# Taking the first 128 steps of a state-space recurrence as matrix sums instead of a scan, in a decoder-layer kernel on eight cores

## The chip, the cores and the metric

The kernel runs on one Trainium2 chip, as one program on 8 cores. Batch entries are four, and each is shared by two cores: core 2b computes output rows 0 to 127 of entry b, core 2b+1 rows 128 to 255. The cores exchange nothing. The metric is the device time of the slowest core in microseconds (us). A core has five engines that run their own instruction streams and wait for each other through semaphores: TensorE (PE) for matrix products, VectorE (DVE), ScalarE (ACT), GpSimd (POOL), and SyncE (SP), which here only starts DMA transfers.

## The reference

One decoder layer on x of 4 x 256 x 256: a delta-rule linear attention, then a selective state-space branch gated by the attention's result, then a mixture of experts, with layer norms between. Only the state-space branch changes. Cut to what matters:

```python
u       = silu(conv(in_proj_w @ ctx) + conv_b)            # 256 channels x 256 steps
dt_lo, Bm, Cm = split(x_proj_w @ u)                       # 8, 16 and 16 rows
delta   = softplus(dt_proj_w @ dt_lo + dt_proj_b)
A       = -exp(A_log)                                     # 256 channels x 16 states
def step(state, (d_t, B_t, C_t, u_t)):                    # over 256 steps
    state = state * exp(d_t * A) + (d_t * u_t) * B_t      # 256 x 16
    y_t   = sum over the 16 states of state * C_t
```

A core needs y only for its own 128 steps, but the state that enters them depends on all steps before. The core with the first half gets zeros for the context of the 128 steps ahead of its own.

## The kernel before

The 256 channels lie on the 128 partitions in two halves (e = 0, 1). The state branch walks the 16 states in pairs, eight rounds (NIT = 8, NS = 2):

- ScalarE, `decays` (L879): decay = exp(delta * A), four instructions of 255 elements a round.
- GpSimd, `inputs` (L453): the product of du = delta * u with the broadcast rows B, 2 states x 2 halves x 256 steps = 1024 elements a round.
- VectorE, `scan` (L1077): one scan instruction over the 1024 elements, then `add_states` (L1083): times C, only the own 128 steps.
- TensorE, `sum_states` (L590): adds the pair's states into one bank with the identity as weights. GpSimd's round i waits for the sum of round i - 4, since four buffers go round.

The rows B and C reach all partitions through DRAM: ScalarE writes `rows`, SP stores them to `scr_x` and reads them back broadcast in eight transfers (3.1 MB written to SBUF in all), after which SP starts the loads of b1, b2 and the two parts of w2 for the experts. delta comes from `dt_all` (L580), ScalarE's softplus and three GpSimd instructions (L512 to L514).

The attention runs beside it. After a triangular solve on VectorE (line L1109 to L1130) TensorE has a long stream of small products, 32x32 weights each: UW, GQ, H, the recurrence S1 to S14, base and O (all through line L607, operation names in the planner). Each float32 matmul is two passes in the trace, and each pass comes with a weight load, so a product is four instructions. The last of the O products is followed by ScalarE's squares (L946), TensorE's ms (L724), ScalarE's logarithm and exponential (L950, L952), VectorE's `on`, TensorE's `wo` (L732), and then the layer norm, the gate `z`, and the transposition yT (L739), from which the expert part starts.

The order on each engine isn't written by hand: the class `Plan` plays a list of operations with estimated durations, and each engine's stream is the order in which they start in that play. Its estimates include a delay for the fetch of TensorE's instructions (BLOCK, FETCH). Into TensorE's stream `keep_awake` (L600) puts matmuls on zeros ahead of some operations, by the table FILL: 38 of them stand ahead of UW0, 9 ahead of wo, 26 ahead of yT. They read a tile of zeros and write a bank that nobody reads.

Of the kernel before, what the change touches and what calls it, by code (L numbers as in the profile page):

```python
# [60 lines left out]
NH = 4  # L61
NBC = 4
BCS = DS // NBC


WIDTHS = dict(ident=P, blk=P, eye16=C, mask_p=C, bias=6, head_mask=HT, head_minus=HT, head_eye=HT * C, convw=2 * DC, convb=2,
              dtb=2, alog=2 * DS, dskip=2, onorm=1, own=2)
# [5 lines left out]
RTD = 96  # L73

# [101 lines left out]
def attention(op, eye, conv):  # L176

    k = op("pe", "k", 0, 1.9, takes=["k"], ins=8)
# [9 lines left out]
    tile_k = op("act", "tile_k", 0, 1.3, [kn])  # L188
# [9 lines left out]
    for w in range(4):  # L198
        p = op("pe", f"P{w}", 0, 1.1, [p, qn], takes=[f"P{w}"], ins=64)
        d = op("dve", f"P{w}", 0, .55, [p, d, beta])  # L200
        a = op("act", f"P{w}", 0, .8, [d, a], frees=[f"P{w}"])
# [3 lines left out]
    tile_t = op("act", "tile_t", 0, 1.3, [s])  # L205
# [9 lines left out]
    for c in range(2):  # L215
        uw.append(parts(f"UW{c}", PARTS, .5, [tile_t, a, vt, *uw], [f"UW{c}"], 16))
    for c in range(2):
        w_.append(op("dve", f"UW{c}", 0, .7, [uw[c], *w_]))
        u_.append(op("act", f"UW{c}", 0, .4, [w_[c], *u_], frees=[f"UW{c}"]))
        p = parts(f"GQ{c}", PARTS, .55, [w_[c], *gq], [f"GQ{c}"], 16)  # L220
        gq.append(op("dve", f"GQ{c}", 0, 1.3, [p], frees=[f"GQ{c}"]))
        h_.append(parts(f"H{c}", PARTS, .6, [u_[c], *h_], [f"H{c}"], 16))
    tile_u = op("act", "tile_u", 0, 1.3, [u_[1]])
    s = op("act", "H0", 0, .2, [h_[0]])
    tile_s, base, o = [], [], []
    for c in range(1, NREC + 1):
# [18 lines left out]
def work():  # L245
# [1142 lines left out]
```

## Time and profile before

| | us |
|---|---|
| median of 3 runs | 163.34 (163.22 to 164.02) |
| the profiled execution | 162.17 |
| its span (first to last instruction, slowest core, core 4) | 160.4 |
| spans of the eight cores | 157.0 to 160.4 |

| engine | busy us | share of the span |
|---|---|---|
| TensorE, matmul | 112.0 | 70% |
| TensorE, weight load | 76.8 | 48% |
| VectorE | 81.7 | 51% |
| ScalarE | 51.5 | 32% |
| GpSimd | 33.1 | 21% |

How to read it: busy shares are averages over stages with different limits, and no engine is near full. The chain of work that ended last gives 42% of the span to TensorE, 25% to "issue" (time in which an engine waited for nothing that the profile shows), 17% to VectorE, 6% to GpSimd, 5% to DMA. The clock that TensorE was granted reads 0.9 or more up to about 44 us (but for a dip between 20 and 32 us), 0.5 from 48 to 96 us, and mostly 0.9 or more after 112 us, in parts of 2.4 GHz.

### The profile page before, as it was taken

The numbers are of one execution on the slowest core, as the hardware profiler recorded it, in microseconds if no ns is written. First come the engines' busy times: TensorE is split into PE (matmuls) and PEld (weight loads), VectorE is DVE, ScalarE is ACT, GpSimd is POOL, SyncE is SP. The second block draws the span as 40 slices with busy tenths as digits, with TensorE's granted clock in tenths as the row PEclk, the third lists the DMA queues.
The fourth block names the chain that finished last, engine by engine and source line by source line (L and its number), as shares of the span: only waits on it lengthen the run. The fifth ranks groups of instructions, "written<-read, shape, count | busy, mean of one in ns | idle before, by whom it ended". The sixth has DMA issues, their size and how long they took to land.

```text
span 160.4 us, 4616 instructions; the slowest of 8 cores (157.0 to 160.4 us)
## 1 busy us (share of the span) xinstructions
PE 112.0 (70%) x2055; PEld 76.8 (48%) x2055; DVE 81.7 (51%) x140; ACT 51.5 (32%) x114; POOL 33.1 (21%) x23
## 2 busy tenths in 40 slices
PE   7949919999723104082666669826999999999970
PEld 2536618544523104061565656522574465778850
DVE  0282327999369932923084000999347468733111
ACT  3007973674473000057043412243302110211300
POOL 0000000005999800018000006950002100000001
PEclk9999985899985555555555555895699999999998
DMA  5999930009689998991000000000000000000000
GB/s 148 254 282 317 339 113 4 2 12 120 101 244 263 135 236 223 323 325 60 4 8 4 4 4 4 0 4 0 0 0 0 0 0 0 4 0 2 0 0 33
DMA packets 8654, 14.32 MB, mean 89 GB/s; under 512 B 641, under 2 KB 6331, under 8 KB 8507
## 3 DMA queue, kind: packets, MB, share of 16 engines
q1 hardware_dynamic: 8203, 13.66, 31.5%
q10 hardware_dynamic: 432, 0.38, 0.9%
q8 instruction: 16, 0.26, 0.7%
q14 instruction: 3, 0.02, 0.1%
HBM read 13.87 MB, written 0.16 MB: 87 GB/s over the span
## 4 chain that ended last, share of the span: by engine, by line
PE 42%; issue 25%; DVE 17%; POOL 6%; DMA 5%; ACT 2%; SPq 1%; POOLq 0%; DVEq 0%; ACTq 0%
PE bank L607 15%; PE bank L790 7%; PE bank L600 6%; DMA qvb<-in_qvb 5%; POOL hst_all L453 5%; PE bank L590 4%; PE bank L768 3%; DVE two L1116 2%; PE bank L622 2%; DVE hst_all L1077 1%; DVE two L1109 1%; PE bank L638 1%; PE bank L779 1%; DVE tt L1110 1%; PE bank L732 1%
## 5 line engine op out<-in xcount | busy, mean ns | idle before, releaser
L1077 DVE TENSOR_TENSOR_SCAN hst_all<-decay,hst_all 128x1024 f32<-128x1024 f32 x8 | 24.5, 3068 | 18.6 <-POOL hst_all L453 14.0
L453 POOL TENSOR_TENSOR hst_all<-du,bc_b 128x1024 f32<-128x1024 f32 x8 | 24.8, 3129 | 38.0 <-PE bank L590 37.9
L600 PE MATMUL bank<-zeros 128*128 128x512 bf16 x115 | 29.1, 408 | 1.2 <-DVE zeros L1262 1.2
L607 PE MATMUL bank<-vkp,tiles 32*32 32x32 f32 (+1 forms) x768 | 13.3, 215 | 13.5 <-issue 12.5
L600 PEld LDWEIGHTS bank<-zeros 128*128 128x128 bf16 x115 | 11.7, 103 | 15.4 <-issue 3.2
L607 PEld LDWEIGHTS bank<-vkp,tiles 32*32 32x32 f32 x768 | 11.8, 137 | 14.7 <-issue 13.1
L590 PE MATMUL bank<-hst_all,const 128*128 128x256 f32 x32 | 13.3, 565 | 4.7 <-DVE hst_all L1083 4.7
L879 ACT ACTIVATE decay<-delta,neg_a 128x255 f32<-128x255 f32 x32 | 13.4, 495 | 5.3 <-DVE hst_all L1077 4.0
L607 PE MATMUL bank<-k_uv,tiles 32*32 32x16 f32 x240 | 5.1, 210 | 13.8 <-issue 13.8
L590 PEld LDWEIGHTS bank<-hst_all,const 128*128 128x128 f32 x32 | 8.2, 275 | 8.1 <-DVE hst_all L1083 6.7
L768 PE MATMUL bank<-w,x3T 128*128 128x352 f32 x36 | 11.8, 464 | 0.0
L790 PE MATMUL bank<-w,hst_all 128*128 128x256 f32 (+1 forms) x50 | 11.6, 381 | 0.1
L607 PEld LDWEIGHTS bank<-k_uv,tiles 32*32 32x32 f32 x240 | 4.5, 150 | 14.1 <-issue 14.1
L522 POOL TENSOR_SCALAR ln_r<-ln_mv 128x1 f32<-128x1 f32 (+1 forms) x3 | 0.7, 222 | 48.5 <-DVEq L1040 48.5
L790 PEld LDWEIGHTS bank<-w,hst_all 128*128 128x128 f32 (+1 forms) x50 | 9.4, 190 | 2.1 <-ACT hst_all L994 0.4
L607 PE MATMUL bank<-qke,tiles 32*32 32x48 f32 (+1 forms) x496 | 7.6, 211 | 3.7 <-issue 3.7
L1083 DVE TENSOR_TENSOR hst_all<-hst_all,bc_c 128x512 f32<-128x512 f32 x8 | 9.1, 1154 | 0.4 <-DVE qke L1192 0.2
L607 PEld LDWEIGHTS bank<-qke,tiles 32*32 32x32 f32 x496 | 6.9, 125 | 4.9 <-issue 4.5
L622 PE MATMUL bank<-xk,qvb 128*128 128x256 f32 x24 | 7.6, 474 | 2.1 <-DMA qvb<-in_qvb 2.1
L512 POOL TENSOR_TENSOR sp_w<-sp_w,sp_z 128x512 f32<-128x512 f32 x1 | 1.3, 1266 | 37.2 <-ACT sp_w L868 37.2
L607 PE MATMUL bank<-v_silu,tiles 32*32 32x16 f32 x224 | 6.5, 213 | 3.4 <-issue 3.3
L994 ACT ACTIVATE hst_all<-bank 128x512 f32<-128x512 f32 (+1 forms) x7 | 3.9, 551 | 14.2 <-PE bank L779 13.8
(137 smaller groups left out, 138.4 us busy)
## 6 DMA issues: line engine op xcount, KB each, us to landing
w<-in_w SPq DMA_DIRECT2D x3, 1056.0 KB, 16.0
bc_b<-scr_x SPq DMA_DIRECT2D x4, 512.0 KB, 11.6
w<-in_w SPq DMA_DIRECT2D x1, 1664.0 KB, 24.0
b<-in_b SPq DMA_DIRECT2D x1, 1584.0 KB, 22.4
w<-in_w SPq DMA_DIRECT2D x1, 1536.0 KB, 29.2
bc_c<-scr_x SPq DMA_DIRECT2D x4, 256.0 KB, 12.4
qvb<-in_qvb SPq DMA_DIRECT2D x1, 768.0 KB, 8.7
late<-in_late SPq DMA_DIRECT2D x1, 528.0 KB, 10.6
```

The source lines that it names most:

```text
L453: return engine.tensor_tensor(h, du[:, :, :].unsqueeze(1).broadcast_to([P, NS, 2, L]), bc_b[:, NS * i:NS * i + NS, :].unsqueeze(2).broadca ...
L590: mm = pe.matmul(o[:, 0:2 * OWN].rearrange("p (e t) -> p e t", e=2), ident, hst[i % NH][:, n, :, L - OWN:L], start=(i == 0 and n == 0), st ...
L600: pe.matmul(bank[IDLE_BANK][:, 0:IDLE_N], zeros[:, 0:P], zeros[:, :], start=True, stop=True)
L607: mm = pe.matmul(o[r, at], w.rearrange("p g n -> p (g n)"), moving[r], start=start, stop=stop, skip_group_check=True)
L622: mm = pe.matmul(to, w, xT[:, kt, :], start=(kt == 0), stop=(kt == KT - 1))
L768: mm = pe.matmul(o[:, 0:FB], x3T[:, kt, :], w1[:, kt, FB * j:FB * j + FB], start=(kt == 0), stop=(kt == KT - 1))
L790: pe.matmul(o[:, 0:D], hT[r, f, :], w2[r, f, :], start=(f == 0), stop=False)
L879: act.activation(decay[i % 2][:, n, e, 1:L], delta[:, e, 1:L], ACT.Exp, scale=neg_a[:, e, NS * i + n:NS * i + n + 1]).then_inc(s_decay, 1)
L994: signal(act.activation(flat(hT[0:r, f_, :]), take(key)[0:r, 0:P * (f_.stop - f_.start)], ACT.Copy), s_hT, which + 1, key)
L1077: dve.tensor_tensor_scan(h, flat(decay[i % 2][:, :, :, :]), h, 0.0, ALU.mult, ALU.add).then_inc(s_scan, 1)
L1083: dve.tensor_tensor(h, h, bc_c[:, NS * i:NS * i + NS, :].unsqueeze(2).broadcast_to([P, NS, 2, OWN]), ALU.mult).then_inc(s_hc, 1)
L1116: note(dve.tensor_tensor(two[c][:, :].rearrange("p (s t r) -> p s t r", s=HC, t=HC), left[:, c, :, :].unsqueeze(2).broadcast_to([P, HC, HC ...
```

## The change

The state that enters the own 128 steps is computed as a sum: state = sum over the first 128 steps s of B_s * delta_s * u_s * exp(A * (sum of delta over the later steps)). For this, steps lie on partitions. What is new:

- `diagonals` on GpSimd: two instructions of 128 x 2048 that write 16 diagonal matrices of A per half (into the tile w2, before the expert weights are loaded there).
- `dt_all` now gives delta for the first 128 steps with steps on partitions and for the own 128 with channels on partitions; the bias is a ninth row of the matmul. `u_columns` transposes u of the first steps, and two matmuls give B with steps on partitions.
- `later_sums` (cum): two matmuls with a triangular matrix give the sums over later steps.
- Eight times: `exponents` (X) on TensorE, 128 x 512 for four states of one half; `carried_decays` (expX) on ScalarE; `carried_products` (zmul) on VectorE, 512 elements; `carried` (st) on TensorE, four matmuls with a 128x128 weight load and one column each.
- `first_states` (h0) on VectorE puts the 32 columns in front of each scan segment. Scans, products with B and C and decays then cover 129 or 128 steps instead of 256; all eight rounds have their own buffer.
- The broadcast transfers of B halve to 2.1 MB in all. b1 is loaded over tiles that are free by then (two waits for long finished work). The two w2 transfers wait for the last expX (`s_ex`).
- The planner's numbers: matmul passes are now counted one by one (BLOCK 128), the "else" advance is 0.

The core of the diff (the rest is in the same manner):

```diff
-BLOCK, FETCH = 256, 3.75
-AHEAD = {"ssm": 0.0, "else": 20.0}
+BLOCK, FETCH = 128, 3.75
+AHEAD = {"ssm": 0.0, "else": 0.0}
...
+    cum = op("pe", "cum", 0, .5, [du], takes=["cum"], ins=4)
+    cum = op("act", "cum", 0, .4, [cum], frees=["cum"])
+    for x in range(2 * NXQ):
+        q = op("pe", "X", x, .95, [cum, diag, ex.get(x - 3)], takes=[f"X{x}"], ins=2)
+        ex[x] = op("act", "expX", x, .62, [q, st.get(x - 2)], frees=[f"X{x}"])
+        zm[x] = op("dve", "zmul", x, .62, [ex[x], dut])
+        st[x] = op("pe", "st", x, 1.0, [zm[x], st.get(x - 1)], takes=["st"] * (x == 0), ins=16)
+    h0 = op("dve", "h0", 0, .2, [st[2 * NXQ - 1]], frees=["st"])
...
             def load_weights():
+                sp.wait_ge(s_conv, 1)
+                sp.wait_ge(s_v, 1)
                 sp.dma_start(b1[:, :], b1_d.partition_broadcast(P)).then_inc(s_b1, 16)
                 sp.dma_start(b2[:, :], b2_d).then_inc(s_b2, 16)
+                sp.wait_ge(s_ex, 2 * NXQ)
                 for j in range(2):
...
+                pool.tensor_tensor(diag_a[:, e, :, :], ident.unsqueeze(1).broadcast_to([P, DS, P]),
+                                   neg_a[:, e, :].unsqueeze(2).broadcast_to([P, DS, P]), ALU.mult).then_inc(s_diag, 1)
...
+            def later_sums():
+                pe.wait_ge(s_tri, 16)
+                pe.wait_ge(s_delta, 1)
+                o = fill("cum")
+                for e in range(2):
+                    mm = pe.matmul(o[:, P * e:P * e + P], delta_t[:, P * e:P * e + P], tri[:, :], start=True, stop=True)
+            def exponents(x):
+                e, q = divmod(x, NXQ)
+                pe.wait_ge(s_diag, e + 1)
+                pe.wait_ge(s_cum, 1)
+                o = fill(f"X{x}")
+                filled(f"X{x}", pe.matmul(o[:, :], cum[:, e, :], diag_a[:, e, NQ * q:NQ * q + NQ, :], start=True, stop=True))
+            def carried(x):
+                e, q = divmod(x, NXQ)
+                o = fill("st") if x == 0 else bank[turns["st"][0]]
+                pe.wait_ge(s_bt, 1)
+                pe.wait_ge(s_zx, x + 1)
+                for k in range(NQ):
+                    n = NQ * q + k
+                    mm = pe.matmul(o[:, 2 * n + e:2 * n + e + 1], z_x[x % 2][:, k, :], b_t[:, n:n + 1], start=True, stop=True)
...
             def scan(i):
                 dve.wait_ge(s_decay, 2 * NS * (i + 1))
-                if i in POOL_DBU:
-                    dve.wait_ge(s_dbu, sum(k <= i for k in POOL_DBU))
-                h = flat(hst[i % NH])
+                dve.wait_ge(s_dbu, i + 1)
+                dve.wait_ge(s_h0, 1)
+                h = flat(hst[i])
                 dve.tensor_tensor_scan(h, flat(decay[i % 2][:, :, :, :]), h, 0.0, ALU.mult, ALU.add).then_inc(s_scan, 1)
```

The first place is TensorE during the solve. Before (L580 is dt, L600 the matmuls on zeros, L607 with vkp the first UW products):

```order
L572 MATMUL bank<-u,xproj 104x256 x2
L600 MATMUL bank<-zeros 128x512 x8
L580 MATMUL bank<-dtlo,dtproj 128x256 x2
L600 MATMUL bank<-zeros 128x512 x38
L607 MATMUL bank<-vkp,tiles 32x32 x160
```

and after (L637 with tri is cum, L675 the zeros, L682 the products, L646 an X):

```order
L618 MATMUL bank<-const,u 128x128 x2
L675 MATMUL bank<-zeros 128x512 x8
L626 MATMUL bank<-dtproj,dtlo 128x256
L628 MATMUL bank<-dtlo,dtproj 128x128 x2
L637 MATMUL bank<-tri,delta 128x128 x2
L675 MATMUL bank<-zeros 128x512 x38
L682 MATMUL bank<-vkp,tiles 32x32 x64
L646 MATMUL bank<-w,cum 128x512
L682 MATMUL bank<-vkp,tiles 32x32 x64
```

cum now stands between dt and the 38 matmuls on zeros, and it waits for delta from GpSimd.

The second place is the end of the product stream on TensorE. Before (L590 the sums of the state rounds, L724 ms, L732 wo, L739 yT):

```order
L590 MATMUL bank<-hst_all,const 128x256 x2
L607 MATMUL bank<-v_silu,tiles 32x16 x8
L590 MATMUL bank<-hst_all,const 128x256 x4
L607 MATMUL bank<-qke,tiles 32x16 x64
L590 MATMUL bank<-hst_all,const 128x256 x4
L600 MATMUL bank<-zeros 128x512 x2
L724 MATMUL bank<-sq_k,const 128x512
L590 MATMUL bank<-hst_all,const 128x256 x2
L600 MATMUL bank<-zeros 128x512 x9
L732 MATMUL bank<-late,sq_q 128x256 x4
L590 MATMUL bank<-hst_all,const 128x256 x2
L600 MATMUL bank<-zeros 128x512 x26
```

and after (L656 an st, L667 the sums, L799 ms, L807 wo):

```order
L656 MATMUL bank<-b_t,z_x 128x1 x4
L682 MATMUL bank<-qke,tiles 32x16 x92
L667 MATMUL bank<-hst_all,const 128x256 x4
L675 MATMUL bank<-zeros 128x512 x2
L799 MATMUL bank<-sq_k,const 128x512
L667 MATMUL bank<-hst_all,const 128x256 x8
L675 MATMUL bank<-zeros 128x512 x9
L807 MATMUL bank<-late,sq_q 128x256 x4
L667 MATMUL bank<-hst_all,const 128x256 x4
L675 MATMUL bank<-zeros 128x512 x26
```

All sixteen sum matmuls now stand behind the products, eight of them between ms and wo.

The third place is ScalarE from the end of the stream. Before (L946 the squares, L879 a round of decays, L950 and L952 the logarithm and exponential of ms, L982 z):

```order
L946 ACTIVATE sq_k<-bank 128x512
L947 ACTIVATE sq_q<-bank 128x512
L879 ACTIVATE decay<-delta,neg_a 128x255 x4
L950 ACTIVATE k_uv<-bank,const 128x512
L952 ACTIVATE k_uv<-k_uv 128x512
L953 ACT_TABLE_LOAD
L982 ACTIVATE z<-z 128x256
```

and after (L1036, L969, L1040, L1042, L1079 are the same in turn):

```order
L969 ACTIVATE decay<-delta,neg_a 128x128 x12
L1036 ACTIVATE sq_k<-bank 128x512
L1037 ACTIVATE sq_q<-bank 128x512
L969 ACTIVATE decay<-delta,neg_a 128x128 x4
L1040 ACTIVATE k_uv<-bank,const 128x512
L1042 ACTIVATE k_uv<-k_uv 128x512
L1043 ACT_TABLE_LOAD
L969 ACT_TABLE_LOAD
L969 ACTIVATE decay<-delta,neg_a 128x128 x8
L1079 ACT_TABLE_LOAD
L1079 ACTIVATE z<-z 128x256
```

The last two rounds of decays moved behind a table load for z, and the table is loaded back for them.

## Rows read from the trace of the kernel before

**Rows 1.** The cores (us from first to last instruction, mean granted clock).
```profile
core 4: 160.4 us, clock 0.784
```

**Rows 2.** Chain of waits, 41 to 70 us (start us, us, what).
```profile
45.19 5.73 issue
...
52.85 9.32 issue
...
64.09 4.53 issue
```

**Rows 3.** Windows in the stream (us, busy per engine (count), PEclk, DMA share, GB/s).
```profile
50.90:62.20 11.30, 1.97 (x130) 1.86 (x131) 6.68 (x2) 1.37 (x4) 4.53 (x2) 0.50 0.98 187
62.20:68.60 6.40, 1.89 (x126) 1.78 (x126) 4.67 (x6) 0.00 (x0) 0.00 (x0) 0.50 0.95 299
68.60:76.00 7.40, 4.21 (x130) 3.21 (x132) 2.29 (x1) 5.26 (x14) 4.16 (x1) 0.50 0.54 190
76.00:95.00 19.00, 11.97 (x717) 11.07 (x720) 5.28 (x7) 5.71 (x20) 0.00 (x0) 0.50 0.02 5
```

**Rows 4.** Page, part 3, instruction queue (packets, MB, share).
```profile
q8 instruction: 16, 0.26, 0.7%
```

**Rows 5.** Timeline of TensorE (start, us, line, operation, count, idle before).
```profile
12.35 1.02 PE L638 MATMUL bank<-sq_k,const 128*128 128x512 f32 x2
...
33.04 8.38 PE L600 MATMUL bank<-zeros 128*128 128x512 bf16 x38
42.35 2.83 PE L607 MATMUL bank<-vkp,tiles 32*32 32x32 f32 x226 [0.94 <-ACT tiles L885]
...
101.34 1.26 PE L607 MATMUL bank<-qke,tiles 32*32 32x16 f32 x128
...
108.83 1.91 PE L724 MATMUL bank<-sq_k,const 128*128 128x512 f32 x2
112.06 2.08 PE L590 MATMUL bank<-hst_all,const 128*128 128x256 f32 x4 [1.31 <-DVE hst_all L1083]
...
124.58 0.38 PE L739 MATMUL bank<-const,y 128*128 128x128 f32 x2
```

**Rows 6.** Windows where TensorE's clock falls or rises.
```profile
29.00:30.00 1.00, 1.00 (x5) 0.78 (x4) 0.93 (x3) 0.69 (x2) 0.00 (x0) 0.69 0.00 0
45.20:50.90 5.70, 0.00 (x0) 0.00 (x0) 4.60 (x2) 2.37 (x7) 5.70 (x3) 0.63 0.84 244
...
101.00:102.50 1.50, 1.50 (x129) 1.16 (x128) 1.50 (x1) 0.00 (x0) 1.50 (x2) 0.90 0.00 0
```

**Rows 7.** Timeline of GpSimd.
```profile
41.02 1.27 POOL L514 TENSOR_TENSOR delta<-delta,sp_l 128x512 f32<-128x512 f32 x1
```

**Rows 8.** Line L453 on GpSimd (ns min, median, max).
```profile
L453 POOL TENSOR_TENSOR hst_all<-du,bc_b x8: 2348/2574/4345, 43.7 to 102.2; 128x1024 f32<-128x1024 f32 x8
```

**Rows 9.** Chain of waits, four short matmul passes late in the program.
```profile
128.96 0.46 PE bank L753 x4
```

**Rows 10.** Page, part 6, DMA issues (count, KB each, us to landing).
```profile
w<-in_w SPq DMA_DIRECT2D x1, 1664.0 KB, 24.0
...
w<-in_w SPq DMA_DIRECT2D x1, 1536.0 KB, 29.2
```

**Rows 11.** Timeline of ScalarE.
```profile
69.51 1.69 ACT L879 ACTIVATE decay<-delta,neg_a 128x255 f32<-128x255 f32 x4
...
110.78 0.69 ACT L950 ACTIVATE k_uv<-bank,const 128x512 f32<-128x512 f32 x1 [4.70 <-PE bank L724]
...
112.23 1.28 ACT L953 ACT_TABLE_LOAD   x1
```

**Rows 12.** Timeline of VectorE.
```profile
9.66 2.69 DVE L1056 SCALAR_TENSOR_TENSOR u<-bank,const,u 128x255 f32<-128x255 f32 x6
...
43.94 0.69 DVE L1181 TENSOR_TENSOR tiles<-bank,const 128x512 f32<-128x512 f32 x1 [2.45 <-PE bank L607]
...
65.26 2.28 DVE L1077 TENSOR_TENSOR_SCAN hst_all<-decay,hst_all 128x1024 f32<-128x1024 f32 x1
```

More of the change, by code:

```diff
@@ L73 @@
 RTD = 96
+DTK = DR + 1
 HOP = 0.15
-BLOCK, FETCH = 256, 3.75
-SSM = ("decay", "dbu", "scan", "add", "sum", "bc")
-AHEAD = {"ssm": 0.0, "else": 20.0}
-POOL_DBU = range(0, NIT)
+BLOCK, FETCH = 128, 3.75
+SSM = ("decay", "dbu", "scan", "add", "sum", "bc", "X", "expX", "zmul", "st", "h0")
+AHEAD = {"ssm": 0.0, "else": 0.0}
 IDLE_BANK, IDLE_N = 7, 512
@@ L176, in attention @@
 def attention(op, eye, conv):
+    records, pair = 2 * NT, .12
     k = op("pe", "k", 0, 1.9, takes=["k"], ins=8)
@@ L336, in decoder_layer @@
         w2 = sb("w2", [P, FT, D])
+        diag_a = w2[:, 0:2 * DS // 2, :].rearrange("p f d -> p (f d)").rearrange("p (e n k) -> p e n k", e=2, n=DS)
         u = sb("u", [P, 2, L])
-        rows = sb("rows", [2 * DS, L])
+        rows = sb("rows", [2 * DS, OWN])
         dtlo = sb("dtlo", [P, L])
+        b_t = sb("b_t", [P, DS])
         neg_a = sb("neg_a", [P, 2, DS])
-        delta = sb("delta", [P, 2, L])
-        du = sb("du", [P, 2, L])
+        delta = sb("delta", [P, 2 * L])
+        du = sb("du", [P, 2, OWN])
+        du_t = sb("du_t", [P, DI])
+        cum = sb("cum", [P, 2, P])
+        z_x = [sb(f"z_x{i}", [P, NQ, P]) for i in range(2)]
         sp_z = sb("sp_z", [P, 2 * L])
@@ L385, in flat @@
             return t.rearrange(f"p {' '.join(names)} -> p ({' '.join(names)})")
-        hst = [hst_all[:, i, :, :, :] for i in range(NH)]
+        hst = [hst_all[:, NS * i:NS * i + NS, :, :] for i in range(NIT)]
+        delta_t = delta[:, 0:DI]
+        delta_own = delta[:, DI:2 * DI].rearrange("p (e t) -> p e t", e=2)
         def col(name):
@@ L541, in _ @@
                     rstd(2, 1)
+                elif name == "diag":
+                    diagonals(which)
                 elif name == "dt":
@@ L803, in _ @@
                     state_rows()
+                elif name == "uT":
+                    u_columns()
+                elif name == "cum":
+                    later_sums()
+                elif name == "X":
+                    exponents(which)
+                elif name == "st":
+                    carried(which)
                 elif name == "dt":
@@ L1267, in _ @@
                     conv()
-                elif name == "dbu":
-                    inputs(which)
+                elif name == "duT":
+                    carried_inputs()
+                elif name == "zmul":
+                    carried_products(which)
+                elif name == "h0":
+                    first_states()
                 elif name == "scan":
@@ L1364 @@
     shared = {k: np.ascontiguousarray(a) for k, a in shared.items()}
-    names = ("xk", "ctx", "const", "qvb", "xproj", "dtproj", "late", "router", "b1", "b2", "w1", "w2")
+    names = ("xk", "ctx", "const", "qvb", "xproj", "dtproj", "tri", "late", "router", "b1", "b2", "w1", "w2")
     in_maps = []
```

195 lines of the change are left out of this document (118 added, 77 removed).

## The prediction

> **What bounds the kernel now.** The sum is made on core 4, span 160.4 us [rows 1]; the execution took 162.17 us, 1.2 below the median of 163.34, so I add the difference to the median.
>
> I read the chain of waits first. Between 42 and 69 us it shows hardly any work, only "issue": gaps of 5.73, 9.32 and 4.53 us [rows 2] in which TensorE waits for no engine. The windows tell what kind of gap this is. About 126 matmul passes run in 1.9 us, then nothing; a pass has a weight load beside it, so that is some 252 instructions. The instruction queue moved 16 packets, 0.26 MB, 16 KB each [rows 4], by which one packet is about one such stretch of instructions. So TensorE runs dry at the end of each block and waits for the next one. The distance between blocks is 11.3, 6.4 and 7.4 us while the transfers for the state branch and the experts run (DMA share 0.98, 0.95, 0.54), and once they are through it is 19 us for 717 passes, 3.35 us for 126 [rows 3]. Since 226 passes ran at once from 42.35 [rows 5], after 9 us in which little was needed, only about the next block is fetched ahead.
>
> The product stream thus sets the end from 42.35 to 102.60 us (E, its last O product [rows 5]), 60.25 us, and from E to yT at 124.58 it is 22.0 us more, in which the late state rounds stand in the way. Everything after yT stays as it is. VectorE's scans are mostly beside the stream, so halving them (2.28 us for 1024 elements [rows 12]) is by itself worth little.
>
> **Term 1: the start of the stream.** Before, the 38 matmuls on zeros ran from 33.04 for 8.38 us, under the solve, and UW0 followed at 42.35 [rows 5]. Now cum stands ahead of them and waits for delta, which GpSimd has at 41.02 + 1.27 = 42.3 [rows 7]. ScalarE's softplus now has two instructions fewer but starts a little later, so I take 42.2. Behind cum are queued all 38 zeros, then UW0, thus the whole stream; VectorE and ScalarE wait for UW0. TensorE has stood still since about 33.5, and with such a gap its clock falls (0.63 over 45.2 to 50.9 without work, 0.50 after it [rows 6, 3]). It comes back some time after work is unbroken: after work began at 23.5 it reads 0.69 in 29 to 30, and 0.90 in 101 to 102.5 [rows 6]. cum is four passes of 128 columns, by half the four passes of 256 at the low clock (2.08 [rows 5]) about 1 us. A zero matmul costs 8.38/38 = 0.22 us at the high clock, twice that at the low. Bounds: high clock throughout, 42.2 + 0.5 + 8.3 = 51.0; low throughout, 42.2 + 1 + 16.6 = 59.8. I take the clock back about 4.5 us after cum starts: 42.2 + 1 + 3.5 us for 8 zeros + 30 x 0.22 = 53.3, near the low end, since unbroken matmuls are what brought it back. Term: **+10.9 us** (+8.7 to +17.5). Nothing hides it.
>
> **Term 2: the stream itself.** By the order there are 1552 passes from UW0 to the last O product, against 1488 before: 8 sum matmuls (16 passes, and 8 more of them) leave it, eight X (16 passes) and 32 one-column matmuls (64) come in. What is gained is the load: the broadcasts start at 35 us and shrink by a third, b1 follows, and both are nearly through by 53 us. So the distances of 11.3, 6.4 and 7.4 us become about 3.5 each. Walked by blocks:
>
> - The first boundary at which a fetch is waited for is some 210 passes after UW0. The block behind it is asked for about 1 us after UW0 and comes 3.5 us later: 57.8.
> - The next eight blocks hold seven X and six st. At the high clock a block's engine time is 126 products at 2.83/226 = 0.0125 us, 1.6, plus X 1.02 (512 columns [rows 5]), plus an st of eight passes, twice the 0.46 us of four short ones [rows 9], 0.92: 3.5 us, as long as the fetch. At the low clock it is 1.9 + 1.91 + 1.84 = 5.6 us. Both ends are open, because the stream held the low clock when it had gaps (0.50 over 76 to 95 [rows 3]), and the gaps close. I take 4.3, a little under the middle: 57.8 + 34.4 = 92.2.
> - The last expX comes at about 91, and releases the w2 transfers, 3.2 MB [rows 10], at 299 GB/s [rows 3] 10.7 us. Before, they lay in the 46 to 72 us; now they meet the last blocks. One fetch then takes 6.9 us, the mean of 6.4 and 7.4 [rows 3], and the next, half under the load, 5: 104.1. The last products follow within 1 us: E at 105.1. Bounds of this collision: nothing (3.5 and 3.5), and two distances of 7.4.
>
> From UW0 to E: 105.1 - 53.3 = 51.8 against 60.25: **-8.4 us**. With term 1, E is 2.5 later than before.
>
> **Term 3: from E to yT.** st 7 stands 92 products ahead of E, so h0 is some 5 us before E and the scans run from there: eight of 516 elements at half of 2.28, 1.15 us, and eight adds. But ScalarE carries four table loads here where it had two; two of them, 2 x 1.28 [rows 11], stand between ms and the last two rounds of decays, whose scans are ahead of the layer norm on VectorE. From E at the low clock: two rounds of sums ahead of ms 4.2, two zeros 0.9, ms 1.91 [rows 5], logarithm and exponential 1.5 (0.69 for the first [rows 11]), two loads 2.6, two rounds of decays 2.4 (1.69 for four of 255 elements [rows 11], so about 1.2 for four of 128), scan and hand-over 1.5: E + 15.0. TensorE has done wo by then (sums 4.5, zeros 2, wo 2 behind ms, E + 15.5). Residual, statistics, last add 2.4, two rounds of sums 2.3, then all 26 zeros 5.7 at the high clock: E + 25.9. At the high clock the first three items are 3.3 us shorter: E + 22.6. Before it was 22.0. I take the middle, **+2.2 us** (+0.6 to +3.9).
>
> **Nothing for the rest.** The tri transfer (64 KB) is small and behind qvb, which is waited for. GpSimd's products (now 512 elements) need about 1.27 each as L514's 512 do [rows 7] and are done by 54 us, before the scans. The diagonals, 4 x 2.35 = 9.4 us [rows 8], run from about 7 us, when GpSimd has nothing else. The conv instructions beside them read one operand from a bank, and such a VectorE instruction took 0.69 us [rows 12] beside a busy GpSimd at 43.94. If that cover fails, conv ends later and kn and all attention behind it (third rival).
>
> Sum: 10.9 - 8.4 + 2.2 = +4.7; I round it down to +4.3, since the clock may come back sooner in both 1 and 3. Span 164.7, and 163.3 + 4.3 = **167.6 us** on the median.
>
> **A rule weighed.** The blocks are 11.3 to 3.35 us apart [rows 3]. The Trainium skill (Runtime: NRT & Kernel Launch, Instruction fetch mechanics) says that the sequencer refills in blocks of 256 instructions, fetching the next while it runs the current, and that the cost of a boundary is mostly hidden. The trace agrees on the block and disagrees on the hiding, since 126 products are shorter than the fetch. If the rule held for the changed stream, the fourth rival would follow.
>
> **Rivals.**
> - *The load moves and the stream wins.* X and st fill only gaps that were there (3.5 us a block): E is 8 x 0.8 = 6.4 earlier, and the tail is at its low end, 1.6 less. 4.3 - 8.0 = -3.7: 159.6 us. For it: 0.5 clock and 7 us of gaps in 19 us [rows 3]. Against: sums of X and st leave no slack even at the high clock. Chance 0.28.
> - *TensorE at the low clock becomes the bound* of the eight blocks: 5.6 instead of 4.3 each, +10.4: 178 us. It decides if X and st don't bring the clock back. Chance 0.12. This and the forecast end slower; it would be one mechanism at one place, L646 and L656.
> - *The diagonals hold VectorE up.* From 7.1 to 16.5 us conv (L1149, L1153) can't run; it is at least the 2.69 [rows 12] and 1 us more long, so it ends at 20.2 and kn, due at 15.05, is 5.3 late: 172.9. It decides once conv ends after 15 us. The row at 43.94 speaks against it for operands from a bank; the conv instructions have one operand from the SBUF too, as that one had, but it is one row. The Trainium skill (SBUF — State Buffer, on the shared port pair) states an exclusive lock for a whole instruction, only against VectorE instructions with two SBUF inputs or in a 2-port mode; by that rule conv is free too. Chance 0.05.
> - *Blocks cost nothing when traffic is light.* Then from 53.3 the stream is 1472 products x 0.0125 + 8 x (1.02 + 0.92) = 34 us, E at 87.3, 17.8 less: 150 us. The 3.35 us without any load speak against it. Chance 0.02.
>
> **How the numbers follow.** The forecast has 0.50, with its own range 163 to 172, of which 0.07 within 0.5% (0.8 us, what a measurement of this kernel can tell from no change); 0.02 of the first rival is there too; 0.03 is left for something slower that I don't see. Faster 0.26 + 0.02 = 0.28; same 0.09; slower 0.43 + 0.12 + 0.05 + 0.03 = 0.63. The range takes in the first rival and the lower half of the second: 159.5 to 175.
>
> **What would show it.** UW0 at 52 to 54 us, with cum right after delta and 38 zeros between (term 1). Block distances without gaps over 2 us from 58 to 90, and one or two long ones after the w2 issue at about 91. E near 105. Two table loads back to back behind ms, and 26 zeros behind the last sum. The prediction is wrong if UW0 starts near 42, if the PE clock reads 0.5 through all X blocks, or if E is below 99.

## The result: 174.5 us, 7.3% slower, and the profile after

The changed kernel takes 174.54 us (median; 173.41 to 175.15) against 163.28 (161.37 to 164.02) for the kernel before on the same chips: ratio 1.073, interval 1.054 to 1.092. The profiled execution took 173.96 us with a span of 172.2 on core 5, against 160.4 on core 4 before [rows 1]. So I account for 11.8 us of span. A program on all eight cores has a second, slower state in some of its executions; a median here is that of all executions, a ratio uses only the fast ones.

First the cores (span, mean granted clock), of which two matter below:

```profile
core 3: 161.2 us, clock 0.825
...
core 5: 172.2 us, clock 0.777
```

The page's slices (40 of 4.3 us each: PE busy, granted clock, DMA busy, in tenths):

```profile
PE   7589949603999569999999988499939999999980
...
PEclk9999978955599965555555555559996999999998
DMA  3999920139940000000000049800000000000000
```

Before, the DMA was busy and TensorE mostly idle from about 45 to 76 us [rows 3, 6]. Now, from about 60 to 98 us, the DMA is idle and TensorE is full, with the clock at 5 for twelve slices in a row. The timeline of TensorE on core 5 (start, us, line, operation, count, idle before) gives the borders of the three terms:

```profile
41.46 1.19 PE L637 MATMUL bank<-tri,delta 128*128 128x128 f32 x4 [8.75 <-issue]
42.45 10.92 PE L675 MATMUL bank<-zeros 128*128 128x512 bf16 x38
53.29 1.52 PE L682 MATMUL bank<-vkp,tiles 32*32 32x32 f32 x128
...
57.75 0.62 PE L682 MATMUL bank<-vkp,tiles 32*32 32x32 f32 x44 [0.97 <-issue]
...
61.87 0.40 PE L682 MATMUL bank<-k_uv,tiles 32*32 32x16 f32 x14 [2.64 <-issue]
...
66.71 1.87 PE L656 MATMUL bank<-b_t,z_x 128*128 128x1 f32 x8
68.44 2.05 PE L646 MATMUL bank<-w,cum 128*128 128x512 f32 x2
...
103.59 0.40 PE L682 MATMUL bank<-v_silu,tiles 32*32 32x16 f32 x14 [1.05 <-issue]
...
110.07 1.26 PE L682 MATMUL bank<-qke,tiles 32*32 32x16 f32 x80 [2.77 <-issue]
111.27 3.78 PE L667 MATMUL bank<-hst_all,const 128*128 128x256 f32 x8
```

These rows answer to [rows 5] and [rows 2]. cum starts at 41.46 after 8.75 us of idle time, the 38 zeros follow it, and UW0 is at 53.29 instead of 42.35. Of the gaps of 5.73, 9.32 and 4.53 us there are left 0.97, 2.64, 1.05 and 2.77. Between 61.87 and 103.59, 1006 passes run with no gap worth a row. The windows of core 5 (us, busy and count per engine, granted clock, DMA share, GB/s) answer to [rows 3]:

```profile
core 5: us, PE busy (x) PEld busy (x) DVE busy (x) ACT busy (x) POOL busy (x), PEclk, DMA share, GB/s
...
62.00:103.00 41.00, 40.54 (x1006) 29.34 (x1005) 6.74 (x11) 9.34 (x26) 0.00 (x0) 0.50 0.05 13
103.00:111.00 8.00, 4.64 (x195) 4.51 (x199) 4.93 (x7) 4.15 (x13) 0.00 (x0) 0.50 1.03 354
```

TensorE of core 5 is busy for 40.5 of 41 us, at 0.50 throughout, the lower of its two levels. The w2 transfers are issued near the end of that stretch, as SyncE's timeline shows:

```profile
98.82 1.34 SPq L511 DMA_DIRECT2D w<-in_w  x2
```

Other cores of the same execution fared better with the same instructions. The same 1132 passes, from the second boundary to the gap ahead of the last 80 product passes, run on core 5 in 48.2 us and on core 3 in 40.1:

```profile
core 5: us, PE busy (x) PEld busy (x) DVE busy (x) ACT busy (x) POOL busy (x), PEclk, DMA share, GB/s
...
61.87:110.07 48.20, 44.38 (x1132) 33.05 (x1133) 10.73 (x16) 12.89 (x37) 0.00 (x0) 0.50 0.20 64
```

```profile
core 3: us, PE busy (x) PEld busy (x) DVE busy (x) ACT busy (x) POOL busy (x), PEclk, DMA share, GB/s
...
59.03:99.17 40.14, 36.99 (x1132) 27.95 (x1133) 10.92 (x16) 12.76 (x37) 0.00 (x0) 0.63 0.24 80
```

and on core 3 some of the X and st, not all, are at the high clock:

```profile
63.87 1.05 PE L656 MATMUL bank<-b_t,z_x 128*128 128x1 f32 x8
64.78 1.10 PE L646 MATMUL bank<-w,cum 128*128 128x512 f32 x2
```

That is 8.1 (7.4 of it engine time) of the 11.0 us by which core 3 is faster (161.2 against 172.2); another 2.5 us is that its UW0 stands at 50.76. The order of the cores isn't by the clock in the stream alone: core 2 had 0.50 over 62 to 103 us too and a span of 168.8, core 0 had 0.55 and 171.8.

The tail, on ScalarE's timeline of core 5, answers to [rows 11]:

```profile
118.29 1.28 ACT L1043 ACT_TABLE_LOAD   x1
119.58 1.28 ACT L969 ACT_TABLE_LOAD   x1
120.88 2.45 ACT L969 ACTIVATE decay<-delta,neg_a 128x128 f32<-128x128 f32 x8
123.34 1.28 ACT L1079 ACT_TABLE_LOAD   x1
```

and on TensorE's:

```profile
128.08 1.13 PE L667 MATMUL bank<-hst_all,const 128*128 128x256 f32 x4 [2.68 <-DVE hst_all L1185]
129.06 7.46 PE L675 MATMUL bank<-zeros 128*128 128x512 bf16 x26
136.35 0.38 PE L814 MATMUL bank<-const,y 128*128 128x128 f32 x2
```

Two table loads stand back to back, and the last two rounds of decays, and with them the last sums, come behind them.

The 26 zeros ahead of yT take 7.46 us where they took 5.78 before. The granted clock tells why; it was still 1.00 through the gap and the last sums, and fell only when the zeros had begun (windows of core 5, in the same columns):

```profile
128.00:129.00 1.00, 0.92 (x4) 0.78 (x5) 0.39 (x3) 0.00 (x0) 0.60 (x1) 1.00 0.00 0
...
130.00:131.00 1.00, 1.00 (x4) 0.33 (x3) 0.85 (x4) 0.67 (x2) 0.00 (x0) 0.50 0.00 0
```

Core 0 of the same execution had the same gap of 2.68 us and kept 1.00:

```profile
130.38 5.77 PE L675 MATMUL bank<-zeros 128*128 128x512 bf16 x26
```

E, where the products end, is 111.3, and yT is at 136.35. Put together:

| | before | after | difference | predicted |
|---|---|---|---|---|
| UW0 starts | 42.35 | 53.29 | +10.9 | +10.9 |
| UW0 to E | 60.25 | 58.0 | -2.2 | -8.4 |
| E to yT | 22.0 | 25.0 | +3.0 | +2.2 |
| yT to the end | 35.8 | 35.8 | 0 | 0 |

The sum is +11.8. One line missed: the stream gives back 2.2 us instead of 8.4.

### The profile page after: what moved, and what is told of

It reads as the page before. It is cut to its first block, busy times and chain, and to the rows that moved or that the text cites. A ratio compares the mean times of both kernels' runs of the same rounds, so it can differ in the third digit from the quotient of the medians.

```text
span 172.2 us, 4856 instructions; the slowest of 8 cores (161.2 to 172.2 us)
## 1 busy us (share of the span) xinstructions
PE 141.0 (82%) x2147; PEld 95.4 (55%) x2147; DVE 69.0 (40%) x151; ACT 55.6 (32%) x123; POOL 25.2 (15%) x25
## 4 chain that ended last, share of the span: by engine, by line
PE 71%; issue 12%; DVE 7%; DMA 6%; POOL 1%; SPq 1%; ACT 0%; POOLq 0%; DVEq 0%
PE bank L682 15%; PE bank L675 14%; PE bank L646 9%; PE bank L656 8%; PE bank L865 6%; DMA early<-in_qvb 6%; PE bank L667 5%; PE bank L697 4%; PE bank L843 3%; PE bank L713 1%; PE bank L854 1%; PE bank L807 1%; DVE ln_st L1132 1%; DVE bc L1352 1%; DVE hst_all L1179 1%
## 5 line engine op out<-in xcount | busy, mean ns | idle before, releaser
L675 PE MATMUL bank<-zeros 128*128 128x512 bf16 x115 | 32.9, 447 | 1.2 <-DVE zeros L1364 1.2
L675 PEld LDWEIGHTS bank<-zeros 128*128 128x128 bf16 x115 | 12.8, 112 | 17.8 <-issue 7.7
L1168 DVE TENSOR_TENSOR z_x<-z_x,du_t 128x512 f32<-128x512 f32 x8 | 5.5, 692 | 32.1 <-ACT z_x L957 32.1
L646 PE MATMUL bank<-w,cum 128*128 128x512 f32 x16 | 15.5, 1073 | 0.0
L656 PE MATMUL bank<-b_t,z_x 128*128 128x1 f32 x64 | 14.9, 355 | 0.0
L656 PEld LDWEIGHTS bank<-b_t,z_x 128*128 128x128 f32 x64 | 14.2, 327 | 0.4
L682 PE MATMUL bank<-vkp,tiles 32*32 32x32 f32 (+1 forms) x768 | 12.5, 211 | 1.0 <-issue 1.0
L682 PEld LDWEIGHTS bank<-vkp,tiles 32*32 32x32 f32 x768 | 11.1, 134 | 3.8 <-issue 3.8
L957 ACT ACTIVATE z_x<-bank 128x512 f32<-128x512 f32 x8 | 4.8, 596 | 25.4 <-PE bank L646 25.3
L697 PE MATMUL bank<-early 128*128 128x256 f32 x32 | 9.9, 462 | 2.8 <-DMA early<-in_xk 2.0
L667 PE MATMUL bank<-hst_all,const 128*128 128x256 f32 x32 | 9.7, 454 | 3.0 <-DVE hst_all L1185 3.0
L682 PE MATMUL bank<-qke,tiles 32*32 32x48 f32 (+1 forms) x496 | 7.8, 218 | 5.2 <-issue 5.2
L843 PE MATMUL bank<-w,x3T 128*128 128x352 f32 x36 | 11.8, 464 | 0.0
L1179 DVE TENSOR_TENSOR_SCAN hst_all<-decay,hst_all 128x516 f32<-128x516 f32 x8 | 9.6, 1222 | 3.4 <-ACT decay L969 3.1
L969 ACT ACTIVATE decay<-delta,neg_a 128x128 f32<-128x128 f32 x32 | 10.0, 389 | 3.0 <-DVE hst_all L1179 2.7
L697 PEld LDWEIGHTS bank<-early 128*128 128x128 f32 x32 | 7.3, 239 | 5.8 <-DMA early<-in_xk 2.9
L682 PEld LDWEIGHTS bank<-qke,tiles 32*32 32x32 f32 x496 | 7.2, 137 | 5.9 <-issue 5.4
L667 PEld LDWEIGHTS bank<-hst_all,const 128*128 128x128 f32 x32 | 6.9, 225 | 5.4 <-DVE hst_all L1185 4.1
L565 POOL TENSOR_TENSOR hst_all<-du,bc 128x512 f32<-128x512 f32 x8 | 9.8, 1270 | 0.1
## 6 DMA issues: line engine op xcount, KB each, us to landing
early<-in_qvb SPq DMA_DIRECT2D x1, 768.0 KB, 10.4
```

Source lines behind the costliest of these rows:

```text
L565: pool.tensor_tensor(hst[i][:, :, :, 1:SEG], du[:, :, :].unsqueeze(1).broadcast_to([P, NS, 2, OWN]), bc_b[:, NS * i:NS * i + NS, :].unsque ...
L646: filled(f"X{x}", pe.matmul(o[:, :], cum[:, e, :], diag_a[:, e, NQ * q:NQ * q + NQ, :], start=True, stop=True))
L656: mm = pe.matmul(o[:, 2 * n + e:2 * n + e + 1], z_x[x % 2][:, k, :], b_t[:, n:n + 1], start=True, stop=True)
L667: mm = pe.matmul(o[:, 0:2 * OWN].rearrange("p (e t) -> p e t", e=2), ident, hst[i][:, n, :, 1:SEG], start=(i == 0 and n == 0), stop=(i == ...
L675: pe.matmul(bank[IDLE_BANK][:, 0:IDLE_N], zeros[:, 0:P], zeros[:, :], start=True, stop=True)
L682: mm = pe.matmul(o[r, at], w.rearrange("p g n -> p (g n)"), moving[r], start=start, stop=stop, skip_group_check=True)
```

## Experiments

All were timed in three rounds against the kernel before; ratios have 95% intervals. The labels that begin with b edit the kernel before, those with a the changed kernel. Where I give two spans, both are of the slowest core of the profiled execution. The changed kernel's own interval is wide (1.054 to 1.092), so edits of 2 to 3 us on it are judged by the stretch of the trace that they touch, and the ratio only says whether the sum agrees.

**b1_fill_behind_delta: the late start alone.** The kernel before, with TensorE made to wait for delta ahead of the 38 zeros. This is term 1 without anything else of the change.

```
+                if name == "UW0" and which == 0:
+                    pe.wait_ge(s_pool, 4)
```

> The kernel before with one wait added: TensorE waits for GpSimd's delta ahead of the 38 zero matmuls. Theory (the queue behind cum costs its time in any kernel, but the stream then meets fewer transfers): UW0 moves from 42.4 to 53.3, b1 and w2 last until about 72 us, so of the three long distances (11.3, 6.4, 7.4) only about two of 7 us are met: the stream is 6 to 8 us shorter, in all 3 to 5 us slower than before. Rival (nothing is given back): 10 to 11 us slower.

Measured 164.29 us (163.65 to 164.91), ratio 1.012 (1.004 to 1.019). From its timeline of TensorE:

```profile
42.48 10.33 PE L600 MATMUL bank<-zeros 128*128 128x512 bf16 x38 [9.23 <-POOL delta L514]
...
62.19 1.53 PE L607 MATMUL bank<-vkp,tiles 32*32 32x32 f32 x94 [6.62 <-issue]
69.86 0.62 PE L607 MATMUL bank<-k_uv,tiles 32*32 32x16 f32 x32 [5.74 <-issue]
73.30 0.75 PE L607 MATMUL bank<-k_uv,tiles 32*32 32x16 f32 x34 [1.51 <-issue]
```

UW0 is at 52.74, 10.4 late, and the whole kernel is only some 2 us longer. The stream from UW0 to E takes 52.9 us instead of 60.25: started later, it meets less of the weight transfers, and the gap of 9.32 us is 5.74 and that of 4.53 is 1.51. So most of the delay is paid out of waits that were there anyway. The expectation of 3 to 5 us was still too high. What the change adds to this kernel is then E at 111.3 against 105.6 and 25.0 against 20.5 us behind E. Of the 5.7 us ahead of E, 0.5 is a later UW0; the rest is X and st together with the w2 transfers, which now meet the end of the stream.

**b2_weights_late: the transfers alone.** The kernel before, with b1, b2 and w2 held until the end of the attention.

```
             def load_weights():
+                sp.wait_ge(s_osq, 1)
                 sp.dma_start(b1[:, :], b1_d.partition_broadcast(P)).then_inc(s_b1, 16)
```

> The kernel before with only the loads of b1, b2 and w2 held until ScalarE has squared O. Theory (instruction fetches of the stream wait among these transfers, so their absence is what the changed kernel gains): the gaps of 9.3, 4.5 and 3.2 us fall to 1.5 each, about 10 to 12 us out of the stream, of which the state rounds at its end may keep a part: 153 to 158 us. Rival (the gaps come from the broadcasts or from fetch itself): within 2 us of before. If the weights then come late for the experts, gaps appear ahead of L790 instead.

Measured 152.13 us (151.65 to 153.53), ratio 0.936 (0.928 to 0.944): 11 us faster than before.

```profile
43.63 2.84 PE L608 MATMUL bank<-vkp,tiles 32*32 32x32 f32 x226 [0.93 <-ACT tiles L886]
52.88 1.53 PE L608 MATMUL bank<-vkp,tiles 32*32 32x32 f32 x94 [6.40 <-issue]
...
56.72 0.63 PE L608 MATMUL bank<-k_uv,tiles 32*32 32x16 f32 x32 [1.91 <-issue]
...
60.16 0.75 PE L608 MATMUL bank<-k_uv,tiles 32*32 32x16 f32 x34 [1.51 <-issue]
```

The same blocks in the same order stand 3.8 and 3.4 us apart where they were 11.3 and 6.4 apart [rows 3]. Only the first gap stays, at 6.40 us, since the broadcasts of the state branch still run there. UW0 to E is 49.8 us. So the weight transfers are what made the gaps long. That what waits is the fetch of instructions is read from the size of the blocks and from the instruction queue [rows 4]; no run touches it apart. The forecast gave the change a stretch of 51.8 us from UW0 to E, and this one wait gets 49.8 without it.

**b7_delta_and_weights: both edits.** If the delay is hidden by the transfers, it should cost more where there are none.

> The kernel before with both edits: TensorE waits for delta ahead of the 38 zero matmuls, and b1, b2 and w2 are held until O is squared. The wait alone cost 2 us, the held loads alone brought 10 to 11. Theory (the wait's 10.9 us are given back only where transfers go out of the way of the stream, and with the loads held only the broadcasts' gap of 6.4 us is left to avoid): 5 to 7 us slower than with the loads held alone, about 158 us. Rival (the stream gains by itself when it starts later): within 2 us of it, about 153.

Measured 155.80 us (155.28 to 158.55), ratio 0.960 (0.951 to 0.969): some 4 us more than b2, where the same wait cost 2 on the kernel before. The direction is that of the theory, the size below its 5 to 7. UW0 is 8.0 us later than in b2 (51.67), but the first gap shrinks from 6.40 to 2.11, and the DMA, at 279 GB/s in that gap in b2, moves nothing in it here:

```profile
56.60 1.11 PE L608 MATMUL bank<-vkp,tiles 32*32 32x32 f32 x91 [2.11 <-issue]
```

That is the part of the delay that is still absorbed: E is 3.9 us later than in b2.

**a2_one_st: less work for TensorE.** One of four matmuls of each st is kept, so three of four carried states are left out and the output is not that of the layer.

```
-                for k in range(NQ):
+                for k in range(1):
```

> The changed kernel with one of the four one-column matmuls of each st (the states of the other three are left out). Theory (in the X blocks TensorE is busy throughout at the low clock, so its engine time is the bound): a block falls from 5.2 by 1.35 us, to 3.9, E some 10 us earlier, 9 to 11 us faster in all. Rival (fetch or the round trip X, expX, zmul, st sets the block): at most the 48 missing passes' share of fetches, 1.3 us.

Measured 168.91 us (168.29 to 169.25), ratio 1.036 (1.029 to 1.044): 5.6 us less than the changed kernel, where 9 to 11 were expected. An st takes 0.59 us where it took 1.87, so the 24 dropped matmuls are some 10 us of engine time. Two rows of its timeline tell where the rest is:

```profile
98.73 1.91 PE L682 MATMUL bank<-qke,tiles 32*32 32x16 f32 x128 [3.03 <-issue]
106.58 0.62 PE L682 MATMUL bank<-qke,tiles 32*32 32x16 f32 x32 [5.93 <-issue]
```

With less engine time gaps come back, small ones (0.46 and 0.89) at first and then 3.03 and 5.93 under the w2 transfers. Up to the first of them eight blocks take 34.3 us, 4.3 each instead of 5.2. So engine time was what bound the blocks of the changed kernel, and the fetch stands right behind it: relief of the one is paid in part to the other. The price is not pure, as the clock rose too (0.66 over 60 to 90 us, with two X of 1.10).

**a5_zeros_in_stream: the clock alone.** Work is added and nothing is taken away: four matmuls on zeros (512 columns) ahead of each X but the first.

```
-FILL = {... ("UW0", 0): 38, ("ms", 0): 2, ...}
+FILL = {... ("UW0", 0): 38, **{("X", x): 4 for x in range(1, 8)}, ("ms", 0): 2, ...}
```

> The changed kernel with four zero matmuls ahead of each of X1 to X7, 28 in all. Theory (the stream is bound by TensorE's time at the 1.2 GHz level: X 1.92, st 1.80 and 1.5 us of products, and the products and one-column matmuls don't bring the clock up): with 512-column zeros in each block the granted clock rises to 1.0, X falls to 1.0 and st to about 0.9 us, the four zeros cost 0.87, and a block is 4.1 instead of 5.2 us: about 6 to 8 us faster. Rival (the clock stays at 0.5 in the stream): each four zeros cost 1.7 us, 12 us slower.

Measured 170.89 us (170.19 to 171.90), ratio 1.051 (1.044 to 1.059), and a span of 169.2 against 172.2. The window and three rows of the timeline:

```profile
62.00:98.00 36.00, 35.00 (x1006) 22.97 (x1006) 6.74 (x11) 9.32 (x26) 0.00 (x0) 0.82 0.02 4
```

```profile
68.57 1.05 PE L656 MATMUL bank<-b_t,z_x 128*128 128x1 f32 x8
69.48 1.02 PE L675 MATMUL bank<-zeros 128*128 128x512 bf16 x4
70.34 1.02 PE L646 MATMUL bank<-w,cum 128*128 128x512 f32 x2
```

The granted clock goes from 0.50 to 0.82. Four of the seven X fall from 2.05 to 1.02 us (three stay at 1.91), and seven of the eight st from 1.87 to 1.05. 1006 passes, 28 of them zeros, now take 35.0 us of TensorE; as many without zeros took 40.5. A block is 4.7 us (eight in 37.3), the stream from UW0 to E 54.2 us instead of 58.0. It is 3 to 4 us in all, less than the 6 to 8 of the theory, which had the clock at 1.00 throughout and a block at 4.1, its zeros included; the two gaps under w2 are also larger, 1.61 and 3.41 us. The rival, that the added zeros only cost, would have shown a longer stream. So it was the clock that made a block 5.2 us.

**a8_w2_late: the last collision.** w2 waits for the end of the attention instead of the last expX.

```
-                sp.wait_ge(s_ex, 2 * NXQ)
+                sp.wait_ge(s_osq, 1)
```

> The changed kernel with the two w2 transfers held until ScalarE has squared O, instead of until the last expX. Theory (they collide with the last two blocks' fetches, gaps 1.05 and 2.77 us): the gaps fall to 0 and about 1, E is 3 us earlier, 2 to 3 us faster; w2 lands some 30 us before the experts need it. Rival (the gaps come from short products alone): no difference.

Measured 170.00 us (169.26 to 171.85), ratio 1.044 (1.036 to 1.052). E is at 106.3 instead of 111.3, and the gaps of 1.05 and 2.77 us are gone. It gives 4.5 us where 2 to 3 were expected. The two gaps are 3.8 of it; the first two gaps of the stream are 1.2 us shorter in this execution as well, and w2 has no part in those.

**a1_cum_behind_fill: the start repaired.** The 38 zeros stand ahead of cum instead of behind it, under the solve as before.

```
-FILL = {... ("UW0", 0): 38, ...}
+FILL = {... ("cum", 0): 38, ...}
```

> The changed kernel with the 38 zero matmuls ahead of cum instead of behind it. Theory (the start of the stream is lost to the queue behind cum, one for one): UW0 starts at about 42.5 instead of 53.3 us, engine time in the X blocks stays 5.2 us a block, so the stream is as long plus one or two slow fetches under the broadcasts: E about 102 to 104, time 7 to 11 us below the changed kernel, about 165 us. Rival (the wait only moved the stream out of the way of the transfers, as in the stream of before with gaps of 5.7 and 9.3 us): most of it is given back, less than 4 us faster.

Measured 170.98 us (168.33 to 174.65), ratio 1.035 (1.026 to 1.045).

```profile
42.47 0.68 PE L637 MATMUL bank<-tri,delta 128*128 128x128 f32 x4 [1.09 <-issue]
...
50.43 0.62 PE L682 MATMUL bank<-vkp,tiles 32*32 32x32 f32 x44 [1.85 <-issue]
...
55.39 0.41 PE L682 MATMUL bank<-k_uv,tiles 32*32 32x16 f32 x14 [3.29 <-issue]
...
105.24 1.27 PE L682 MATMUL bank<-qke,tiles 32*32 32x16 f32 x80 [4.97 <-issue]
```

UW0 is at 43.72, 9.6 earlier, E at 106.5, 4.8 earlier. By the ratios the kernel is 6 us faster than the changed one (1.035 against 1.073). Half of what UW0 gained is given back by E, part of it in the larger gaps at 50.43, 55.39 and 105.24. It is between the theory and its rival.

**a7_cum_and_weights: start and transfers.** a1, with b1, b2 and w2 held to the end of the attention.

> The changed kernel with the 38 zero matmuls ahead of cum, and b1, b2 and w2 all held until ScalarE has squared O. With cum alone moved, UW0 came 9.6 us earlier, but the stream became 4.8 us longer. Theory (that part went to fetches that met b1 at 48 to 55 us and w2 at 100 to 105 us: gaps 1.85, 3.29, 0.49 and 4.97 us): without these transfers two gaps of about 1.5 stay, 6 to 8 us faster than with cum alone moved, about 163 us. Rival (the loads only lie differently): within 2 us of it.

Measured 160.66 us (158.69 to 163.99), ratio 0.979 (0.971 to 0.988), 9 us less than a1 by the ratios, where 6 to 8 were expected. The products end at 96.6, and the window from 50 to 90 us is full at the low clock:

```profile
50.00:90.00 40.00, 38.59 (x929) 27.52 (x929) 7.12 (x13) 9.15 (x25) 2.80 (x3) 0.52 0.01 3
```

UW0 (42.92) to E is 53.7 us against b2's 49.8, and E to yT 24.5 against 20.5. With the transfers gone from both and the start repaired, the change makes the stream 4 us longer and the stretch behind it another 4.

**a4_short_fill_yT and a3_decays_ahead: the tail.** a4 takes 10 instead of 26 zeros ahead of yT. a3 puts the last two rounds of decays ahead of ms on ScalarE.

```
-FILL = {... ("yT", 0): 26, ...}
+FILL = {... ("yT", 0): 10, ...}
```

> The changed kernel with 10 instead of 26 zero matmuls ahead of yT. Theory (behind the late last sum they end 5 us after the gate is ready, 136.4 against 131.4): yT follows the gate, 4 to 5 us faster, less up to 1 us if the clock is low in the first matmuls of the expert part. Rival (something else holds yT): no difference.

a4 measured 171.40 us (169.69 to 171.74), ratio 1.051 (1.041 to 1.060). From E at 113.3 to yT at 134.16 it is 20.8 us against 25.0, so the zeros held up yT by some 4 us; the sum moved by 3.

```
+_act = [k for k in PLAN.order["act"] if k not in (("decay", NIT - 2), ("decay", NIT - 1))]
+_at = _act.index(("ms", 0))
+PLAN.order["act"] = _act[:_at] + [("decay", NIT - 2), ("decay", NIT - 1)] + _act[_at:]
```

> The changed kernel with the last two rounds of decays ahead of ms on ScalarE, so that two table loads go. Theory (after ms the chain is table loads, decays, scan, layer norm): scans 6 and 7 move from 122.2 to about 118, but wo ends at 123.9 on TensorE behind the 16 sum passes and 9 zeros, so the norm starts 1.4 us earlier at most and the last sum about 1.5 to 2: 1 to 2 us faster. Rival (wo and the zeros set it alone): no difference.

a3 measured 172.74 us (171.94 to 175.03), ratio 1.060 (1.052 to 1.067). From E to yT it is 22.3 us, 2.7 less, but 1.7 of that is the 26 zeros, which ran at the high clock here:

```profile
128.43 5.77 PE L678 MATMUL bank<-zeros 128*128 128x512 bf16 x26
```

What is left for the decays is 1.0 us, the gaps of TensorE ahead of the last sums (0.34 and 2.68 us, now one of 2.08), at the low end of the expected 1 to 2. As core 0 of the changed kernel ran its zeros in 5.77 us too, nothing shows that the edit kept the clock up. The whole kernel is 1.8 us shorter by the medians, which the intervals can't tell from nothing.

**a9_all_edits: a version that beats both.** All edits together on the changed kernel: zeros ahead of cum, zeros in the stream, weights late, decays ahead, the short fill.

> The changed kernel with five edits: zeros ahead of cum, b1 and w2 held until O is squared, four zeros ahead of each of X1 to X7, the last decays ahead of ms, 10 zeros ahead of yT. Theory (all terms are at different places and add up): from the 166.5 us span with cum alone moved, 6 for the transfers, 3 for the clock in the stream, 4 for decays and yT fill: a span near 153 and a time near 155 us, faster than before and about that of the kernel before with the loads held (152). Rival (once transfers and clock are mended, fetch of 1600 passes at 3.45 us a block is the bound again and takes back the clock's gain): 158 us or more.

Measured 152.36 us (151.47 to 153.35), ratio 0.933 (0.925 to 0.942), 22 us less than the change as it was made. Its slices of the clock and the end of its stream:

```profile
PEclk9999996599999758999996975589999999999995
```

```profile
90.87 2.65 PE L686 MATMUL bank<-qke,tiles 32*32 32x16 f32 x184
```

The stream runs from 43.76 to 93.5, 49.8 us, just as long as b2's with no X and no st in it. b2 has 152.13 (0.928 to 0.944), and this has 152.36 (0.925 to 0.942): nothing tells the two apart. So the changed kernel with everything mended is no faster than the kernel before with its loads held. With only start and transfers mended (a7) it was some 7 us slower than b2 by the ratios; the zeros in the stream, the decays and the short fill brought that back. None of those three was tried on b2, so what the change itself is worth beside a kernel tuned as far isn't shown; no run has it as a gain over b2.

## Why the prediction missed

The forecast was 167.6 us (+4.3) and the result 174.5 (+11.3). The direction and the range were right, the size was not. By its steps:

- *Bound.* Right. b2 shows that the long gaps in the stream came from the transfers.
- *Term 1, +10.9.* Right in size and in its parts, UW0 at 53.29 for 53.3. cum was as forecast (1.19 us). Some luck is in the exact hit: the zeros were 0.8 us longer (10.92 for 10.1), and cum began 0.7 us earlier (41.46 for 42.2).
- *Term 2, the distances.* The first two boundaries are at 57.75 (57.8 predicted) and 61.87. The Trainium skill's sentence (Runtime: NRT & Kernel Launch, Instruction fetch mechanics), that the cost of a boundary is mostly hidden, is borne out by part of this trace: where a block had 5.2 us of engine time the boundaries between 61.87 and 102 left no gap; the block from 57.75 had 1.5 us, and 2.64 us of waiting stood behind it.
- *Term 2, the eight blocks at 4.3 us each.* **This is the step that failed.** It stood on a choice between 3.5 us at the high clock and 5.6 at the low, "a little under the middle", because the gaps close. They closed, and the clock stayed at 0.50. The first of the eight blocks, without X or st, took 4.1 us and the other seven 5.2 each (41.72 us for the eight behind the first, 1006 passes): 40.6 us instead of 34.4 from 57.75 to about 98.4. That is 6.2 us, the whole miss in E (111.3 for 105.1). From 61.87 to 103.59 seven X take 2.05 each and seven st 1.87 each, 27 of 41 us. a5 raised the clock with added work and got X of 1.02 and st of 1.05, as the high-clock sum had them (1.02 and 0.92). The sign that the prediction named for being wrong came true: 0.5 through all the X of these blocks. Its prices at the low clock were good; what was off there is the count. It charged every block with an X, an st and 126 products, though by its own count eight blocks hold seven X and six st. With what seven of them really held, seven X, six st and some 820 products, its low-clock prices give an estimate of 37 us, and 36.5 were measured; 5.6 a block was too much.
- *Term 2, the collision.* It is there, as a8 shows, and the sum is about right: the last two blocks took some 11.7 us for 11.9, 6 us later than forecast, since the w2 issue was later as well (98.82 for 91). Part of that is luck: the split was 5.2 and 6.5 instead of 6.9 and 5, and the waits in them are 3.8 us (1.05 and 2.77) where the forecast had 4.9 above two distances of 3.5. Engine time at the low clock made up the rest.
- *Term 3, +2.2.* It was +3.0, inside its bounds. The two table loads stood where they were expected. 26 zeros took 7.46 us, not 5.7, as the clock fell to 0.50 within them.
- *Diagonals at no cost.* Right. The two GpSimd products ran from 9.66 for 7.17 us, and the conv instructions beside them took 2.68 us, against 2.69 before:

```profile
9.66 7.17 POOL L550 TENSOR_TENSOR w<-const,neg_a 128x2048 f32<-128x2048 f32 x2 [8.84 <-ACT neg_a L940]
```

```profile
12.63 2.68 DVE L1153 SCALAR_TENSOR_TENSOR u<-bank,const,u 128x255 f32<-128x255 f32 x6
```

  The conv did end after 15 us (15.3), the third rival's sign, but for another reason: VectorE's first work had waited for the transfer of the constants until 9.00 (6.55 before), and the conv for TensorE until 11.60 (8.62 before). Once begun, it was not slowed. So the third rival did not happen. Nor did the fourth, as a gap of 2.64 us is left with no traffic (4 GB/s from 57.7 to 61.9).
- *Which case it was.* The second rival, TensorE at the low clock as the bound, had 178 us and a chance of 0.12. It was this one, with a block of 5.2 us where it had 5.6; the result lies between it and the forecast because the first block had no X and the others fewer products than it counted. A better weighing would have put the low clock first. Its support stood in [rows 3]: 0.50 over 76 to 95, a stretch that was already two thirds busy. I read this as the result of gaps, and no row of the trace showed products and short matmuls alone bringing the clock back.
- *Slowest core.* The sum was made for one core and the clock was taken as that core's. In the same execution cores 3 and 7 had 0.62 and 0.58 over 62 to 103 us and spans of 161.2 and 162.6. The highest of the eight was 0.62, so no core came to the middle of the two levels, and the time goes by one of those that stayed at the low one.
- *The rest of the miss* is small: 0.8 us in the tail and the 0.4 that was rounded off the sum.

What stays open is why cores of one execution are granted different clocks in the same stretch, why the clock fell in the last zeros of core 5 and not of core 0, and what it is in the matmuls on zeros that brings the clock back. No run here separates that.

## What to carry to other kernels

Where a stream of short instructions shows "issue" gaps under DMA traffic, hold back the loads that are needed late first: one wait on the kernel before was worth 11 us here, as fast as five edits made the changed one, and it took away what a restructuring was meant to gain. Where work is added to a stretch at the low clock, price it at the low clock, and ask for the slowest core. A fill that belongs to the instruction behind it changes its meaning when another, waiting instruction is put between it and the work that it bridged.

## What the runs showed of the chip that I had not expected

- A TensorE that is busy for 40.5 of 41 us can stay at the low level (0.50) all through, with small products, one-column and 512-column fp32 matmuls in it. The same instructions on another core of the same execution were granted 0.63 and took 40.1 us where they took 48.2. 28 matmuls on zeros of 512 columns (bf16) in the same stretch brought the clock to a mean of 0.82.
- A one-column fp32 matmul is not cheap: 0.23 us a pass at the low clock (1.87 for eight) and 0.13 at the high (1.05 for eight).
- Two fp32 products of 2048 elements by 128 partitions on GpSimd took 3.6 us each (7.17 for both), where I had worked out 4.7 from the rows at half the size [rows 8].
- Blocks of short matmuls stood 11.3 and 6.4 us apart beside the weight transfers [rows 3], and 3.8 and 3.4 without them (b2), which was worth 11 us of 163.
